# Second-layer sorted tiles: expert numbers read for four quads at once, and output products of high and low weights together, 256 columns wide

## The chip, the cores and the metric

The kernel runs on 1 core of one Trainium2 chip. The metric is the device time of one execution in microseconds (us).

## The reference

The input x has 4 batches of 1024 tokens of width 128. Two layers follow one another, each of an attention-like part and a mixture of experts, all added to x:

```
x = x + scan_layer(layernorm(x), W)                 # gated linear recurrence over the tokens
x = x + top1_experts(layernorm(x), 8 experts, 128 -> 512 -> 128, relu)
x = x + attention(layernorm(x), wq, wk, wv, wo)     # per batch, 1024 x 1024 scores
x = x + top4_experts(layernorm(x), 16 experts, 128 -> 256 -> 128, gelu)
```

The change is in the last one. Every token picks the four experts with the largest router probabilities; each gives gelu(t @ w1[e] + b1[e]) @ w2[e] + b2[e], and the four are added with their renormalised probabilities.

## The kernel before, in words

**Precision.** Every matmul operand is a high and a low float16 part; a product is the sum high x high, high x low and low x high, in float32 in PSUM.

**The second layer's experts.** Per batch b (4 of them) the 1024 x 4 picks are sorted by expert into 48 tiles of 128 rows (some of them filled up), and 4 tiles make a quad: 12 quads a batch, 48 in all. Quads run in one order over all batches, and each engine has its own program, in order, tied to the others by semaphores.

- GpSimd (POOL) first scatters each batch's normalised tokens into DRAM with 32 indirect DMAs (`dispatch`, L593), batch after batch, once the batch's positions are made (`r_pos`, L1238). Then it gathers each batch's results with 32 indirect DMAs (`collect`, L604), batch after batch: after all of the batch's quads are stored, and for b >= 2 after batch b - 2 was combined, since `stage_a` and `stage_b` alternate.
- SyncE (SP) loads each quad's rows, turned, with two DMA transposes (`rows_in`, L484) into four rotating buffers, and stores the quad's outputs (`rows_out`, L490) when the copy of the output sums has ended. In its loop stands rows_in(q), then rows_out(q - 3).
- TensorE, `quad1`: hidden1(q, 0), reading the four expert numbers of quad q + 1 into registers (`experts_of1`, L1493), output1(q - 1, 0), hidden1(q, 1), output1(q - 1, 1). A pair is two tiles. hidden1 is per tile and half of the 256 hidden columns three matmuls of 128 columns (L1357 to L1359) and one for the bias (L1513). output1 is per tile two times three matmuls (L1528 to L1530) and one for the bias (L1531), into bank 6 or 7, one bank a quad.
- ScalarE, `quad1`: per pair two Gelus of the same bank, to float32 (L726) and to float16 (L728).
- VectorE, `quad1`: per pair the low half, float32 less float16 (L1309). After both pairs `output1`: the copy of quad q - 1's four output tiles from PSUM to `ysb` (L1315). In quads 22 to 29, 32 to 39 and 40 to 47 then `combine` (L1322) of one token tile of batch 0, 1 and 2: four scaled additions of gathered rows. It waits for the gathers of tile pairs, eight at a time (L1319). `COMBINE_AT` sets the three numbers. Batch 3's eight tiles are combined after the last quad.

Batch 3's tokens are normalised, routed and sorted between quads 1 and 9 on ScalarE, VectorE and TensorE; its positions stand behind quad 8 on VectorE (L1340). The first layer's experts (`output`, L1442 to L1456, on TensorE; L1084 to L1091 on VectorE) already have 256 columns: the tile of weights `w2_parts` holds high and low side by side, and VectorE copies the low sums (L1089) and adds the high ones (L1091).

```
        def after(engine, semaphore, count):
            if not (isinstance(count, int) and count <= 0):
                engine.wait_ge(semaphore, count)
```

Of the kernel before, what the change touches and what calls it, by code (L numbers as in the profile page):

```python
# [13 lines left out]
ALU = mybir.AluOpType  # L14
# [8 lines left out]
P = 128  # L23
# [5 lines left out]
def build(nc, L0_attn_x, L0_attn_W, L0_ffn_Wr, L0_ffn_br, L0_ffn_ln_g, L0_ffn_ln_b, L0_ffn_W1, L0_ffn_b1,  # L29
# [4 lines left out]
    TB = 4  # L34
# [21 lines left out]
    SB = QB * TB  # L56
    Q1 = B * QB
    XS1 = 4
    COMBINE_AT = (22, 32, 40)


# [6 lines left out]
    with ExitStack() as ctx:  # L68
# [3 lines left out]
        def sem(name):  # L72
            return ctx.enter_context(nc.semaphore(name))

        ps = ctx.enter_context(nc.psum_tensor("ps", [P, 8, N], F32))
# [17 lines left out]
        c2_rows = sb("c2_rows", [P, D], F16)  # L93
# [71 lines left out]
        ysb = sb("ysb", [P, 2, N])  # L165
# [37 lines left out]
        h_hi, h_lo = h_parts[:, 0], h_parts[:, 1]  # L203
# [138 lines left out]
        gath1 = [[sem(f"gath1_{b}_{t}") for t in range(TB)] for b in range(2)]  # L342
        in_xs1 = [sem(f"in_xs1_{k}") for k in range(XS1)]
        y_st1 = [sem("y_st1_0"), sem("y_st1_1")]
        h1_mm = sem("h1_mm")
        gelu1 = sem("gelu1")
        lo1 = sem("lo1")
        y1_mm = sem("y1_mm")
        y1_cp = sem("y1_cp")
        yadd1 = sem("yadd1")  # L350

# [40 lines left out]
        def turn_bank(i, k):  # L392

            return i if k == 0 else i % 4

        def qk_bank(m):

            return 4 + m if m < 2 else m
# [13 lines left out]
        def _(sp):  # L412
# [73 lines left out]
            def rows_out(q):  # L486

                b, k = q // QB, q % QB
                sp.wait_ge(y1_cp, q + 1)
                sp.dma_start(ys1_dram[b][k * N:(k + 1) * N, :].rearrange("(t p) d -> p t d", p=P),  # L490
                             ysb[:, q % 2, :].rearrange("p (t d) -> p t d", t=TB)).then_inc(y_st1[q % 2], 16)

# [121 lines left out]
        def _(act):  # L614
# [22 lines left out]
            for i in range(-4, NB):  # L637
                j = i + 1
                if 0 <= j < NB:
                    h = j % 2  # L640
# [75 lines left out]
            for q in range(QUADS):  # L716
                quad(q, q % 2, next_features=q + 1 < QUADS)
                if 2 <= q < QUADS - 2:
                    scaled_weights(q - 2)

            def quad1(q, par):
                for pr in range(2):
                    buf = 2 * par + pr
                    act.wait_ge(h1_mm, q * 2 + pr + 1)
                    after(act, lo1, q * 2 + pr - 3)
                    nc.scalar.activation(h32[:, buf, :], ps[:, 2 + buf, :], ACT.Gelu, scale=1.0 / WS)  # L726
                    after(act, y1_mm, q - 1)
                    nc.scalar.activation(h_hi[:, buf, :], ps[:, 2 + buf, :], ACT.Gelu, scale=1.0 / WS).then_inc(gelu1, 1)  # L728

            act.wait_ge(pw_t, 1)  # L730
            nc.scalar.mul(pw_hi[:].rearrange("p n d -> p (n d)"), ps[:, 7, :], WS).then_inc(pw_hi_done, 1)
# [95 lines left out]
            def token_exp(b):  # L827

                act.wait_ge(r_shift, b + 1)
                nc.scalar.activation(e1[:], d1[:], ACT.Exp).then_inc(r_exp1, 1)  # L830
# [32 lines left out]
            for q in range(Q1):  # L863
                if q == 1:
                    token_deviations(B - 1)
                quad1(q, q % 2)
                if q in (1, 2):
                    token_normals(B - 1, q - 1)
                if q == 2:
                    token_high(B - 1)  # L870
                if q in (3, 4):
                    token_turned(B - 1, q - 3, 1)
                if q == 6:
                    token_exp(B - 1)


        @block.vector
        def _(dve):
# [26 lines left out]
            TT, TS, STT = nc.vector.tensor_tensor, nc.vector.tensor_scalar, nc.vector.scalar_tensor_tensor  # L905
# [54 lines left out]
            for i in range(NB + 1):  # L960
                if i < NB:
                    h = i % 2
# [156 lines left out]
            for g in range(G):  # L1119
                for b in range(g * B // G, (g + 1) * B // G):  # L1120
                    dve.wait_ge(gath[b], 16 * JT)
                    for t in range(b * JT, (b + 1) * JT):
                        ins = STT(out=x[:, t, :], in0=yg[:, t, :], scalar=gate[:, t:t + 1], in1=x[:, t, :], op0=ALU.mult, op1=ALU.add)  # L1123
# [180 lines left out]
            def quad1(q, par):  # L1304
                for pr in range(2):
                    buf = 2 * par + pr
                    dve.wait_ge(gelu1, q * 2 + pr + 1)
                    after(dve, y1_mm, q - 1)
                    TT(h_lo[:, buf, :], h32[:, buf, :], h_hi[:, buf, :], ALU.subtract).then_inc(lo1, 1)  # L1309

            def output1(q, par):

                dve.wait_ge(y1_mm, q + 1)
                after(dve, y_st1[par], 16 * (q // 2))
                nc.vector.tensor_copy(ysb[:, par, :], ps[:, 6 + par, :]).then_inc(y1_cp, 1)  # L1315

            def combine(b, t):

# [8 lines left out]

            for q in range(Q1):
                quad1(q, q % 2)
                if q > 0:  # L1330
                    output1(q - 1, 1 - q % 2)
                if q == 1:
                    token_scale(B - 1)
                if q == 3:
                    token_low(B - 1)
                    tile_experts(2)
                if q == 6:
                    token_top(B - 1, 1)
                if q == 8:
                    token_positions(B - 1, 1)  # L1340
                if q == 9:
                    tile_experts(3)
                for b in range(B - 1):
                    if 0 <= q - COMBINE_AT[b] < JT:
                        combine(b, q - COMBINE_AT[b])
            output1(Q1 - 1, 1)
            for t in range(JT):
                combine(B - 1, t)

# [2 lines left out]
        def _(pe):  # L1352
            mm = nc.tensor.matmul
# [46 lines left out]
            for i in range(NB + 1):  # L1400
# [90 lines left out]
            def experts_of1(tile, n):  # L1491

                return nc.values_load_multi_w_load_instructions(  # L1493
                    tex1[0:1, ds(tile, n)], (mybir.EngineType.PE,), min_val=0, max_val=E1 - 1,
                    skip_runtime_bounds_check_because="the sort's last step takes the minimum with E1 - 1 of a count")[1]

            def one_expert(tile):

                return sel1[:, tile:tile + 1].to_broadcast([P, P])
# [15 lines left out]

            def output1(q, pr, par, pair):
                buf = 2 * par + pr
                pe.wait_ge(lo1, q * 2 + pr + 1)
                if pr == 0:
                    after(pe, y1_cp, q - 1)  # L1520
                for i in range(2):
                    t = 2 * pr + i
                    o = ps[:, 6 + par, t * P:(t + 1) * P]
                    for c in range(NI1):
                        w = ds(pair[i] * NI1 + c, 1)
                        both = w2_parts[:, w].rearrange("p a h n -> p (a h n)")
                        cols = slice((i * NI1 + c) * P, (i * NI1 + c + 1) * P)
                        mm(o, h_hi[:, buf, cols], both[:, 0:P], start=c == 0, stop=False)  # L1528
                        mm(o, h_hi[:, buf, cols], both[:, P:2 * P], start=False, stop=False)  # L1529
                        mm(o, h_lo[:, buf, cols], both[:, 0:P], start=False, stop=False)  # L1530
                    ins = mm(o, one_expert(q * TB + t), c2_rows[:], start=False, stop=True)  # L1531
                if pr == 1:
                    ins.then_inc(y1_mm, 1)

            def quad1(q, par, before, experts):

                coming = None
                for pr in range(2):
                    hidden1(q, pr, par, experts[2 * pr:2 * pr + 2])
                    if pr == 0 and q + 1 < Q1:  # L1540
                        if q + 1 == 2 * QB:
                            pe.wait_ge(r_tex, 2 * B)
                        coming = experts_of1((q + 1) * TB, TB)
                    if q > 0:
                        output1(q - 1, pr, 1 - par, before[2 * pr:2 * pr + 2])
                return experts, coming

            def token_turn(b, half, bank):

# [26 lines left out]
            for n in range(4):  # L1576
                ins = nc.tensor.transpose(ps[:, 7, n * P:(n + 1) * P], pw_raw[:, n, :], ident[:])
# [110 lines left out]
            pe.wait_ge(x3_done, B)  # L1688
            pe.wait_ge(r_lgread, B - 1)
            pe.wait_ge(r_cntread, B - 1)  # L1690
            before, experts = None, experts_of1(0, TB)
            for q in range(Q1):
                before, experts = quad1(q, q % 2, before, experts)
                if q in (3, 4):
                    if q == 4:
                        pe.wait_ge(r_t32, 2 * B - 1)
                    token_turn(B - 1, q - 3, 1)
                if q == 5:
                    token_logits(B - 1, 1)
                if q == 7:  # L1700
                    pe.wait_ge(r_lgread, B)
                    token_ranks(B - 1, 1)
# [28 lines left out]
```

## Time and profile before

| | us |
|---|---|
| median of 3 runs | 767.34 (767.3 to 768.06) |
| profiled execution | 766.5 |
| its span | 764.6 |

| engine | busy us | share of span |
|---|---|---|
| TensorE matmul (PE) | 530.9 | 69% |
| TensorE weight load (PEld) | 409.1 | 54% |
| VectorE (DVE) | 508.4 | 66% |
| ScalarE (ACT) | 367.9 | 48% |
| GpSimd (POOL) | 364.3 | 48% |

The span is the time from the first to the last instruction of the profiled execution. Matmuls are pipelined: their durations overlap, so the rate is read from starts. Lines are those of the kernel before.

### The profile page before, as it was taken

How to read it: one execution, taken by the hardware profiler on the slowest of the kernel's cores; microseconds unless marked ns; L12 is line 12 of the kernel's file. 1: busy time of each engine (PE TensorE's matmuls, PEld its weight loads, DVE VectorE, ACT ScalarE, POOL GpSimd, SP SyncE). 2: the span in 40 equal slices, each digit the busy share in tenths (PEclk: the TensorE clock that was granted, in tenths of full speed). 3: DMA queues.
4: the chain of work that ended last, by engine and by line, in shares of the span. 5: the costliest groups of instructions: out<-in, count | busy, mean ns of one | idle time of the engine just before them, and what ended most of it. 6: DMA issues, size and time to landing. Idle time of an engine off the chain costs nothing.

```text
span 764.6 us, 17175 instructions
## 1 busy us (share of the span) xinstructions
PE 530.9 (69%) x5864; PEld 409.1 (54%) x5864; DVE 508.4 (66%) x1288; ACT 367.9 (48%) x666; POOL 364.3 (48%) x371
## 2 busy tenths in 40 slices
PE   2363731899992338898969773999999999999300
PEld 1231630799881014755537373777777777777200
DVE  4589984467667897869897947577444665666322
ACT  3573640366638148276765752855444444444100
POOL 4000047400706903122067677775777777276374
PEclk9785555899995579999989976999999999999755
DMA  8992004723321060000011151475778979587221
GB/s 241 406 420 114 1 29 138 235 57 85 108 61 55 14 219 1 2 1 2 1 39 50 38 105 49 98 167 132 161 158 157 152 169 193 130 181 154 90 65 51
DMA packets 122911, 86.58 MB, mean 113 GB/s; under 512 B 60400, under 2 KB 110272, under 8 KB 122832
## 3 DMA queue, kind: packets, MB, share of 16 engines
q1 hardware_dynamic: 112592, 64.49, 31.0%
q0 software_dynamic: 10240, 20.99, 11.3%
q8 instruction: 55, 0.90, 0.5%
q14 instruction: 24, 0.20, 0.1%
HBM read 26.72 MB, written 46.14 MB: 95 GB/s over the span
## 4 chain that ended last, share of the span: by engine, by line
PE 38%; DVE 26%; issue 12%; POOL 10%; ACT 9%; DMA 5%; POOLq 0%; SPq 0%; ACTq 0%; DVEq 0%
PE ps L1357 4%; POOL stage_b L604 4%; DVE h_parts L1266 4%; PE ps L1359 4%; DMA xs_t<-xs_scratch 4%; PE ps L1358 3%; PE ps L1529 3%; DVE ysb L1315 3%; PE ps L1366 3%; ACT h_parts L728 3%; PE ps L1528 3%; PE ps L1452 2%; PE ps L1623 2%; DVE x L1123 2%; POOL xs_scratch L558 2%
## 5 line engine op out<-in xcount | busy, mean ns | idle before, releaser
L1309 DVE TENSOR_TENSOR h_parts<-h,h_parts 128x512 f16<-128x512 f32 x96 | 65.9, 690 | 92.4 <-ACT h_parts L728 69.0
L726 ACT ACTIVATE h<-ps 128x512 f32<-128x512 f32 x96 | 57.3, 597 | 121.5 <-PE ps L1513 112.2
L1528 PE MATMUL ps<-w_parts,h_parts 128*128 x384 | 85.1, 225 | 16.8 <-DVE ysb L1315 12.5
L1357 PE MATMUL ps<-wB,w_hi 128*128 128x128 f16 x384 | 87.5, 228 | 7.7 <-DVE rank L1233 4.6
L1529 PE MATMUL ps<-w_parts,h_parts 128*128 x384 | 87.2, 227 | 0.3
L1358 PE MATMUL ps<-wB,w_hi 128*128 128x128 f16 x384 | 86.0, 224 | 0.0
L1359 PE MATMUL ps<-wB,w_lo 128*128 128x128 f16 x384 | 86.0, 224 | 0.0
L1513 PE MATMUL ps<-sel,c_rows 128*128 128x128 f16 x384 | 85.0, 221 | 0.0
L1530 PE MATMUL ps<-w_parts,h_parts 128*128 x384 | 84.0, 219 | 0.0
L604 POOL DMA_INDIRECT stage_a<-ys_scratch,pos x64 | 63.0, 985 | 31.6 <-issue 31.6
L604 POOL DMA_INDIRECT stage_b<-ys_scratch,pos x64 | 61.3, 957 | 33.2 <-issue 33.2
L565 POOL DMA_INDIRECT h_parts<-ys_scratch,pos x32 | 30.8, 962 | 75.8 <-DMA ys_scratch<-ysb 66.7
L558 POOL DMA_INDIRECT xs_scratch<-h,pos x16 | 17.0, 1064 | 98.9 <-DVE pos L1040 94.3
L728 ACT ACTIVATE h_parts<-ps 128x512 f16<-128x512 f32 x96 | 56.9, 593 | 0.0
L1100 DVE SCALAR_TENSOR_TENSOR s_lo<-ps,s_hi 128x512 f16<-128x512 f32 x48 | 33.0, 690 | 33.0 <-ACT s_hi L699 32.3
L593 POOL DMA_INDIRECT xs_scratch<-s_hi,pos x32 | 34.2, 1069 | 43.4 <-DVE pos L1238 34.0
L1623 PE MATMUL ps<-v_hi,stage_b 128*128 128x130 f16 x256 | 48.7, 230 | 7.5 <-DVE h_parts L1266 7.5
L1528 PEld LDWEIGHTS ps<-w_parts,h_parts 128*128 128x128 f16 x384 | 36.9, 96 | 29.7 <-issue 25.2
L699 ACT ACTIVATE s_hi<-ps 128x512 f16<-128x512 f32 x48 | 28.6, 596 | 44.4 <-PE ps L1439 44.1
L1624 PE MATMUL ps<-v_lo,stage_b 128*128 128x130 f16 x256 | 48.7, 228 | 0.0
L1625 PE MATMUL ps<-v_hi,h_parts 128*128 128x130 f16 x256 | 48.6, 228 | 0.0
L1322 DVE SCALAR_TENSOR_TENSOR x<-stage_b,gate,x 128x128 f32<-128x128 f32 x64 | 22.2, 353 | 37.5 <-DMA stage_b<-ys_scratch,pos 35.8
(287 smaller groups left out, 1975.2 us busy)
## 6 DMA issues: line engine op xcount, KB each, us to landing
xs_scratch<-ysb SPq DMA_DIRECT2D x30, 512.0 KB, 10.5
ys_scratch<-ysb SPq DMA_DIRECT2D x60, 256.0 KB, 2.4
xs_t<-xs_scratch SPq DMA_DIRECT2D x12, 256.0 KB, 3.1
x<-in_L_attn_x_dram SPq DMA_DIRECT2D x4, 512.0 KB, 6.1
stage_a<-in_L_ffn_W_dram SPq DMA_DIRECT2D x1, 2048.0 KB, 8.5
stage_b<-in_L_ffn_W_dram SPq DMA_DIRECT2D x1, 2048.0 KB, 14.8
stage_a<-in_L_ffn_w_dram SPq DMA_DIRECT2D x1, 2048.0 KB, 10.5
stage_b<-in_L_ffn_w_dram SPq DMA_DIRECT2D x1, 2048.0 KB, 16.5
```

The costliest lines, as they stand in the source:

```text
L604: nc.gpsimd.indirect_dma_start(yg1[b % 2][:, t, k, :], None, ys1_dram[b], bass.IndirectOffsetOnAxis(pos1[:, b, t * K1 + k:t * K1 + k + 1], ...
L726: nc.scalar.activation(h32[:, buf, :], ps[:, 2 + buf, :], ACT.Gelu, scale=1.0 / WS)
L728: nc.scalar.activation(h_hi[:, buf, :], ps[:, 2 + buf, :], ACT.Gelu, scale=1.0 / WS).then_inc(gelu1, 1)
L1309: TT(h_lo[:, buf, :], h32[:, buf, :], h_hi[:, buf, :], ALU.subtract).then_inc(lo1, 1)
L1357: mm(out, a[0], b[0], start=True, stop=False)
L1358: mm(out, a[0], b[1], start=False, stop=False)
L1359: return mm(out, a[1], b[0], start=False, stop=last)
L1513: ins = mm(o, c1_rows[:, c * P:(c + 1) * P], one_expert(q * TB + t), start=False, stop=True)
L1528: mm(o, h_hi[:, buf, cols], both[:, 0:P], start=c == 0, stop=False)
L1529: mm(o, h_hi[:, buf, cols], both[:, P:2 * P], start=False, stop=False)
L1530: mm(o, h_lo[:, buf, cols], both[:, 0:P], start=False, stop=False)
L1623: mm(o, ph, v_hi[:, kt, :], start=kt == 0, stop=False)
```

## The change

Expert numbers: before the loop TensorE loads quad 0's four, and those of quads 1 to 3; then, where its list is empty, sixteen for four quads. Outputs: the high activations meet both weight parts in one matmul of 256 columns, so that a tile has 256 columns of sums, a pair a bank, and the banks rotate over 6, 7 and 0. ScalarE copies a pair's low sums to `ysb`, behind its Gelus of the pair of the same number in the next quad; VectorE adds the high sums there. Waits are counted by pairs.

```
@@ -56,6 +56,7 @@
     SB = QB * TB
     Q1 = B * QB
     XS1 = 4
+    AT_ONCE = 4
     COMBINE_AT = (22, 32, 40)
 
 
@@ -346,6 +347,7 @@
         gelu1 = sem("gelu1")
         lo1 = sem("lo1")
         y1_mm = sem("y1_mm")
+        y1_low = sem("y1_low")
         y1_cp = sem("y1_cp")
         yadd1 = sem("yadd1")
 
@@ -392,6 +394,10 @@
         def turn_bank(i, k):
 
             return i if k == 0 else i % 4
+
+        def out_bank(n):
+
+            return (6, 7, 0)[n % 3]
 
         def qk_bank(m):
 
@@ -486,7 +492,7 @@
             def rows_out(q):
 
                 b, k = q // QB, q % QB
-                sp.wait_ge(y1_cp, q + 1)
+                sp.wait_ge(y1_cp, 2 * (q + 1))
                 sp.dma_start(ys1_dram[b][k * N:(k + 1) * N, :].rearrange("(t p) d -> p t d", p=P),
                              ysb[:, q % 2, :].rearrange("p (t d) -> p t d", t=TB)).then_inc(y_st1[q % 2], 16)
 
@@ -718,14 +724,25 @@
                 if 2 <= q < QUADS - 2:
                     scaled_weights(q - 2)
 
+            def low_sums(q, pr):
+
+                n = 2 * q + pr
+                act.wait_ge(y1_mm, n + 1)
+                if pr == 0:
+                    after(act, y_st1[q % 2], 16 * (q // 2))
+                nc.scalar.copy(ysb[:, q % 2, pr * 2 * P:(pr + 1) * 2 * P].rearrange("p (t n) -> p t n", t=2),
+                               ps[:, out_bank(n), :].rearrange("p (t h n) -> p t h n", t=2, h=2)[:, :, 1]).then_inc(y1_low, 1)
+
             def quad1(q, par):
                 for pr in range(2):
                     buf = 2 * par + pr
                     act.wait_ge(h1_mm, q * 2 + pr + 1)
                     after(act, lo1, q * 2 + pr - 3)
                     nc.scalar.activation(h32[:, buf, :], ps[:, 2 + buf, :], ACT.Gelu, scale=1.0 / WS)
-                    after(act, y1_mm, q - 1)
+                    after(act, y1_mm, q * 2 + pr - 3)
                     nc.scalar.activation(h_hi[:, buf, :], ps[:, 2 + buf, :], ACT.Gelu, scale=1.0 / WS).then_inc(gelu1, 1)
+                    if q > 0:
+                        low_sums(q - 1, pr)
 
             act.wait_ge(pw_t, 1)
             nc.scalar.mul(pw_hi[:].rearrange("p n d -> p (n d)"), ps[:, 7, :], WS).then_inc(pw_hi_done, 1)
@@ -872,6 +889,8 @@
                     token_turned(B - 1, q - 3, 1)
                 if q == 6:
                     token_exp(B - 1)
+            for pr in range(2):
+                low_sums(Q1 - 1, pr)
 
 
         @block.vector
@@ -1305,14 +1324,17 @@
                 for pr in range(2):
                     buf = 2 * par + pr
                     dve.wait_ge(gelu1, q * 2 + pr + 1)
-                    after(dve, y1_mm, q - 1)
+                    after(dve, y1_mm, q * 2 + pr - 3)
                     TT(h_lo[:, buf, :], h32[:, buf, :], h_hi[:, buf, :], ALU.subtract).then_inc(lo1, 1)
-
-            def output1(q, par):
-
-                dve.wait_ge(y1_mm, q + 1)
-                after(dve, y_st1[par], 16 * (q // 2))
-                nc.vector.tensor_copy(ysb[:, par, :], ps[:, 6 + par, :]).then_inc(y1_cp, 1)
+                    if q > 0:
+                        output1(q - 1, pr)
+
+            def output1(q, pr):
+
+                n = 2 * q + pr
+                dve.wait_ge(y1_low, n + 1)
+                y = ysb[:, q % 2, pr * 2 * P:(pr + 1) * 2 * P].rearrange("p (t n) -> p t n", t=2)
+                TT(y, ps[:, out_bank(n), :].rearrange("p (t h n) -> p t h n", t=2, h=2)[:, :, 0], y, ALU.add).then_inc(y1_cp, 1)
 
             def combine(b, t):
 
@@ -1327,8 +1349,6 @@
 
             for q in range(Q1):
                 quad1(q, q % 2)
-                if q > 0:
-                    output1(q - 1, 1 - q % 2)
                 if q == 1:
                     token_scale(B - 1)
                 if q == 3:
@@ -1343,7 +1363,8 @@
                 for b in range(B - 1):
                     if 0 <= q - COMBINE_AT[b] < JT:
                         combine(b, q - COMBINE_AT[b])
-            output1(Q1 - 1, 1)
+            for pr in range(2):
+                output1(Q1 - 1, pr)
             for t in range(JT):
                 combine(B - 1, t)
 
@@ -1515,24 +1536,22 @@
 
             def output1(q, pr, par, pair):
                 buf = 2 * par + pr
-                pe.wait_ge(lo1, q * 2 + pr + 1)
-                if pr == 0:
-                    after(pe, y1_cp, q - 1)
+                n = 2 * q + pr
+                pe.wait_ge(lo1, n + 1)
+                after(pe, y1_cp, n - 2)
                 for i in range(2):
                     t = 2 * pr + i
-                    o = ps[:, 6 + par, t * P:(t + 1) * P]
+                    o = ps[:, out_bank(n), i * 2 * P:(i + 1) * 2 * P]
                     for c in range(NI1):
                         w = ds(pair[i] * NI1 + c, 1)
                         both = w2_parts[:, w].rearrange("p a h n -> p (a h n)")
                         cols = slice((i * NI1 + c) * P, (i * NI1 + c + 1) * P)
-                        mm(o, h_hi[:, buf, cols], both[:, 0:P], start=c == 0, stop=False)
-                        mm(o, h_hi[:, buf, cols], both[:, P:2 * P], start=False, stop=False)
-                        mm(o, h_lo[:, buf, cols], both[:, 0:P], start=False, stop=False)
-                    ins = mm(o, one_expert(q * TB + t), c2_rows[:], start=False, stop=True)
-                if pr == 1:
-                    ins.then_inc(y1_mm, 1)
-
-            def quad1(q, par, before, experts):
+                        mm(o, h_hi[:, buf, cols], both, start=c == 0, stop=False)
+                        mm(o[:, 0:P], h_lo[:, buf, cols], both[:, 0:P], start=False, stop=False)
+                    ins = mm(o[:, 0:P], one_expert(q * TB + t), c2_rows[:], start=False, stop=True)
+                ins.then_inc(y1_mm, 1)
+
+            def quad1(q, par, before, experts, more):
 
                 coming = None
                 for pr in range(2):
@@ -1540,10 +1559,12 @@
                     if pr == 0 and q + 1 < Q1:
                         if q + 1 == 2 * QB:
                             pe.wait_ge(r_tex, 2 * B)
-                        coming = experts_of1((q + 1) * TB, TB)
+                        if not more:
+                            more = experts_of1((q + 1) * TB, AT_ONCE * TB)
+                        coming, more = more[:TB], more[TB:]
                     if q > 0:
                         output1(q - 1, pr, 1 - par, before[2 * pr:2 * pr + 2])
-                return experts, coming
+                return experts, coming, more
 
             def token_turn(b, half, bank):
 
@@ -1688,9 +1709,9 @@
             pe.wait_ge(x3_done, B)
             pe.wait_ge(r_lgread, B - 1)
             pe.wait_ge(r_cntread, B - 1)
-            before, experts = None, experts_of1(0, TB)
+            before, experts, more = None, experts_of1(0, TB), experts_of1(TB, (AT_ONCE - 1) * TB)
             for q in range(Q1):
-                before, experts = quad1(q, q % 2, before, experts)
+                before, experts, more = quad1(q, q % 2, before, experts, more)
                 if q in (3, 4):
                     if q == 4:
                         pe.wait_ge(r_t32, 2 * B - 1)
```

## Rows read from the trace of the kernel before

**Rows 1.** The instructions of single lines, L1315 and L1091: durations in ns, first and last start.

```profile
L1315 DVE COPY ysb<-ps x48: 678/684/685, 486.1 to 713.8; 128x512 f32<-128x512 f32 x48
...
L1091 DVE TENSOR_TENSOR ysb<-ps,ysb x24: 423/425/426, 141.1 to 228.3; 128x256 f32<-128x256 f32 x24
```

**Rows 2.** Timeline of POOL: start, us, line, op, idle before.

```profile
526.23 0.97 POOL L593 DMA_INDIRECT xs_scratch<-xT_lo,pos  x1 [6.32 <-DVE pos L1238]
...
568.92 0.97 POOL L604 DMA_INDIRECT stage_a<-ys_scratch,pos  x1 [0.30 <-issue]
...
610.17 0.94 POOL L604 DMA_INDIRECT stage_b<-ys_scratch,pos  x1 [0.30 <-issue]
...
649.41 0.94 POOL L604 DMA_INDIRECT stage_b<-ys_scratch,pos  x1 [0.30 <-issue]
662.73 0.94 POOL L604 DMA_INDIRECT stage_a<-ys_scratch,pos  x1 [12.38 <-issue]
...
717.73 0.94 POOL L604 DMA_INDIRECT stage_b<-ys_scratch,pos  x1 [14.02 <-issue]
```

**Rows 3.** The chain that ended last: start, us, what.

```profile
712.51 2.40 DMA ys_scratch<-ysb
...
756.77 2.43 DMA stage_b<-ys_scratch,pos
```

**Rows 4.** Timeline of TensorE over one quad, first matmul of each pair.

```profile
639.93 0.23 PE L1528 MATMUL ps<-w_parts,h_parts 128*128 x1 [0.34 <-DVE ysb L1315]
...
641.13 0.22 PE L1357 MATMUL ps<-wB,w_hi 128*128 128x128 f16 x1
...
642.15 0.23 PE L1528 MATMUL ps<-w_parts,h_parts 128*128 x1
...
643.32 0.23 PE L1357 MATMUL ps<-wA,w_hi 128*128 128x128 f16 x1
...
644.27 0.22 PE L1513 MATMUL ps<-sel,c_rows 128*128 128x128 f16 x1
644.83 0.23 PE L1528 MATMUL ps<-w_parts,h_parts 128*128 x1 [0.34 <-DVE ysb L1315]
```

**Rows 5.** Windows: busy us (instructions), granted clock, DMA share, GB/s.

```profile
569.00:610.10 41.10, 38.14 (x512) 30.91 (x510) 21.52 (x42) 18.45 (x34) 31.42 (x32) 1.00 0.90 157
610.10:650.60 40.50, 37.11 (x497) 30.02 (x495) 24.93 (x52) 18.45 (x34) 30.73 (x32) 1.00 0.84 177
650.60:662.70 12.10, 11.34 (x156) 9.29 (x154) 7.47 (x17) 5.22 (x10) 0.00 (x0) 1.00 0.53 128
```

**Rows 6.** Timeline of TensorE in the first layer's experts.

```profile
177.04 0.27 PE L1452 MATMUL ps<-w_parts,s_hi 128*128 x1
177.15 0.22 PE L1453 MATMUL ps<-w_parts,s_lo 128*128 x1
177.20 0.27 PE L1452 MATMUL ps<-w_parts,s_hi 128*128 x1
```

**Rows 7.** The instructions that read the tile of expert numbers, durations in ns.

```profile
L1493 PEldq TENSOR_LOAD <-tex x48: 328/332/365, 475.3 to 702.7; - x48
```

**Rows 8.** Groups by line and form, 470 to 730: busy us, mean ns, idle before.

```profile
L1309 DVE TENSOR_TENSOR h_parts<-h,h_parts 128x512 f16<-128x512 f32 x96 | 65.9, 690 | 92.4 <-ACT h_parts L728 69.0 <-PE ps L1531 15.4 <-issue 7.8
...
L726 ACT ACTIVATE h<-ps 128x512 f32<-128x512 f32 x96 | 57.3, 597 | 121.5 <-PE ps L1513 112.2 <-issue 9.2
L728 ACT ACTIVATE h_parts<-ps 128x512 f16<-128x512 f32 x96 | 56.9, 593 | 0.0
...
L1322 DVE SCALAR_TENSOR_TENSOR x<-stage_a,gate,x 128x128 f32<-128x128 f32 x64 | 22.5, 352 | 1.7
```

**Rows 9.** Timeline of SP's queue.

```profile
644.77 0.38 SPq L490 DMA_DIRECT2D ys_scratch<-ysb  x1
645.27 2.47 SPq L484 DMA_TRANSPOSE wB<-xs_scratch  x2
```

**Rows 10.** Timeline of VectorE: the first combine of batch 0.

```profile
591.10 1.51 DVE L1322 SCALAR_TENSOR_TENSOR x<-stage_a,gate,x 128x128 f32<-128x128 f32 x4
```

More of the change, by code:

```diff
@@ L58, in build @@
     XS1 = 4
+    AT_ONCE = 4
     COMBINE_AT = (22, 32, 40)
@@ L348, in build @@
         y1_mm = sem("y1_mm")
+        y1_low = sem("y1_low")
         y1_cp = sem("y1_cp")
@@ L394, in turn_bank, with out_bank @@
             return i if k == 0 else i % 4
+        def out_bank(n):
+            return (6, 7, 0)[n % 3]
         def qk_bank(m):
@@ L488, in rows_out @@
                 b, k = q // QB, q % QB
-                sp.wait_ge(y1_cp, q + 1)
+                sp.wait_ge(y1_cp, 2 * (q + 1))
                 sp.dma_start(ys1_dram[b][k * N:(k + 1) * N, :].rearrange("(t p) d -> p t d", p=P),
@@ L719, in _, with low_sums @@
                     scaled_weights(q - 2)
+            def low_sums(q, pr):
+                n = 2 * q + pr
+                act.wait_ge(y1_mm, n + 1)
+                if pr == 0:
+                    after(act, y_st1[q % 2], 16 * (q // 2))
+                nc.scalar.copy(ysb[:, q % 2, pr * 2 * P:(pr + 1) * 2 * P].rearrange("p (t n) -> p t n", t=2),
+                               ps[:, out_bank(n), :].rearrange("p (t h n) -> p t h n", t=2, h=2)[:, :, 1]).then_inc(y1_low, 1)
             def quad1(q, par):
@@ L726, in quad1 @@
                     nc.scalar.activation(h32[:, buf, :], ps[:, 2 + buf, :], ACT.Gelu, scale=1.0 / WS)
-                    after(act, y1_mm, q - 1)
+                    after(act, y1_mm, q * 2 + pr - 3)
                     nc.scalar.activation(h_hi[:, buf, :], ps[:, 2 + buf, :], ACT.Gelu, scale=1.0 / WS).then_inc(gelu1, 1)
+                    if q > 0:
+                        low_sums(q - 1, pr)
             act.wait_ge(pw_t, 1)
@@ L874, in _ @@
                     token_exp(B - 1)
+            for pr in range(2):
+                low_sums(Q1 - 1, pr)
         @block.vector
@@ L1307, in quad1, with output1 @@
                     dve.wait_ge(gelu1, q * 2 + pr + 1)
-                    after(dve, y1_mm, q - 1)
+                    after(dve, y1_mm, q * 2 + pr - 3)
                     TT(h_lo[:, buf, :], h32[:, buf, :], h_hi[:, buf, :], ALU.subtract).then_inc(lo1, 1)
[L1311 to L1315, printed above, removed]
+                    if q > 0:
+                        output1(q - 1, pr)
+            def output1(q, pr):
+                n = 2 * q + pr
+                dve.wait_ge(y1_low, n + 1)
+                y = ysb[:, q % 2, pr * 2 * P:(pr + 1) * 2 * P].rearrange("p (t n) -> p t n", t=2)
+                TT(y, ps[:, out_bank(n), :].rearrange("p (t h n) -> p t h n", t=2, h=2)[:, :, 0], y, ALU.add).then_inc(y1_cp, 1)
             def combine(b, t):
@@ L1329, in _ @@
                 quad1(q, q % 2)
-                if q > 0:
-                    output1(q - 1, 1 - q % 2)
                 if q == 1:
@@ L1345, in _ @@
                         combine(b, q - COMBINE_AT[b])
-            output1(Q1 - 1, 1)
+            for pr in range(2):
+                output1(Q1 - 1, pr)
             for t in range(JT):
@@ L1517, in output1 @@
                 buf = 2 * par + pr
-                pe.wait_ge(lo1, q * 2 + pr + 1)
-                if pr == 0:
-                    after(pe, y1_cp, q - 1)
+                n = 2 * q + pr
+                pe.wait_ge(lo1, n + 1)
+                after(pe, y1_cp, n - 2)
                 for i in range(2):
                     t = 2 * pr + i
-                    o = ps[:, 6 + par, t * P:(t + 1) * P]
+                    o = ps[:, out_bank(n), i * 2 * P:(i + 1) * 2 * P]
                     for c in range(NI1):
@@ L1527, in output1, with quad1 @@
                         cols = slice((i * NI1 + c) * P, (i * NI1 + c + 1) * P)
[L1528 to L1535, printed above, removed]
+                        mm(o, h_hi[:, buf, cols], both, start=c == 0, stop=False)
+                        mm(o[:, 0:P], h_lo[:, buf, cols], both[:, 0:P], start=False, stop=False)
+                    ins = mm(o[:, 0:P], one_expert(q * TB + t), c2_rows[:], start=False, stop=True)
+                ins.then_inc(y1_mm, 1)
+            def quad1(q, par, before, experts, more):
                 coming = None
@@ L1542, in quad1 @@
                             pe.wait_ge(r_tex, 2 * B)
-                        coming = experts_of1((q + 1) * TB, TB)
+                        if not more:
+                            more = experts_of1((q + 1) * TB, AT_ONCE * TB)
+                        coming, more = more[:TB], more[TB:]
                     if q > 0:
                         output1(q - 1, pr, 1 - par, before[2 * pr:2 * pr + 2])
-                return experts, coming
+                return experts, coming, more
             def token_turn(b, half, bank):
@@ L1690, in _ @@
             pe.wait_ge(r_cntread, B - 1)
-            before, experts = None, experts_of1(0, TB)
+            before, experts, more = None, experts_of1(0, TB), experts_of1(TB, (AT_ONCE - 1) * TB)
             for q in range(Q1):
-                before, experts = quad1(q, q % 2, before, experts)
+                before, experts, more = quad1(q, q % 2, before, experts, more)
                 if q in (3, 4):
```

## The prediction, made before the changed kernel ran

> **What bounds the kernel now.** I read the page first, then one line's instructions, the timeline of POOL's queue, TensorE over one quad, the groups by line and the windows. Times are us from the start of the profiled execution.
>
> The stage touched starts near 476 and runs for 48 quads. Its 48 copies of output sums, one a quad, start from 486.1 to 713.8 [rows 1]: a quad takes 227.7/47 = 4.84. But the run doesn't end there. Batch 3's 32 gathers start on POOL at 717.73 [rows 2], the last starts at 756.77 and lands 2.43 later [rows 3], and sums and stores end the span at 764.6: a tail of 46.9 that no part of the change touches. The question is when the last batch's gathers may start, and two chains meet there: the quads, and POOL's own queue.
>
> POOL works in order: it scatters four batches, then gathers four. Batch 3's scatters start at 526.23 after 6.3 of waiting for their positions (made behind quad 8), batch 0's gathers follow at 568.92 and batch 1's at 610.17 without a gap; only then has POOL room, 12.4 before batch 2's and 14.0 before batch 3's [rows 2]. Each gap holds the 0.3 that stands between any two. So were the quads free, POOL alone would give back 6.3 + 12.1 + 13.7 = 32; more is worth nothing. A third chain cuts it further (the combines, below).
>
> **Wide products.** A quad on TensorE is two output and two hidden pairs [rows 4]: output 639.93 to 641.13 = 1.20 and 642.15 to 643.32 = 1.17; hidden 641.13 to 642.15 = 1.02 for 16 matmuls (0.064 each). The granted clock is 1.00, the 2.4 GHz level [rows 5]. An output pair has 14 matmuls of 128 columns; after, 4 of 256 and 6 of 128, the same columns with four weight loads fewer. The first layer has this very form: 0.11 from the wide one to the narrow, 0.05 to the next [rows 6]. So 4 x 0.11 + 6 x 0.055 = 0.77, and 0.80 with the register arithmetic of a new expert. Saved: 1.20 + 1.17 - 1.60 = 0.77 a quad; between 0 and 0.83, the rate of rows 6 with nothing added.
>
> The Trainium skill (TensorE: Matmul & The Clock Gate, Back-to-back issue gap) has 81 ns a matmul sustained at 128 columns and 131 ns at 512; with 98 ns at 256, an estimate halfway by columns, the saving would be 0.5 a quad and the time some 748. The trace doesn't agree at 128: the hidden pair shows 64 ns.
>
> **Expert numbers.** One load of four takes 0.33 [rows 7], inside the 0.50 that TensorE lacks between the last hidden matmul (644.27 + 0.06) and the output one at 644.83 [rows 4]. Of 48 loads 13 are left. No row shows a load of sixteen: between 0.33 (a fixed delay; 35 x 0.33/48 = 0.24 a quad saved) and four times that (nothing saved). I take the first, since it is one instruction of the same kind. TensorE alone then needs 4.84 - 0.77 - 0.24 = 3.8 a quad.
>
> **Low sums on ScalarE, additions on VectorE.** The copy of 0.68 becomes two of 256 columns on ScalarE (between half of 0.593 and all of it [rows 8]; 0.4 taken) and two additions of 0.425 on VectorE, timed in the first layer [rows 1]. ScalarE: 2 x (0.597 + 0.593) + 0.8 = 3.2 a quad. VectorE: 2 x 0.69 + 0.85 + 4 x 0.352 = 3.6 in a quad with a combine [rows 8]. Both fit into 3.8, narrowly. Behind ScalarE's new wait for the output sums stands the next Gelu; the sums are done 0.8 after the hidden pair and the two Gelus before the wait take 1.2, so they cover it. TensorE's wait for a free bank looks back three pairs and is met a pair early; bank 0, the third, has no other use in this stage.
>
> **ysb and SP.** The wait for the store of two quads earlier moves from the end of VectorE's quad to the front of ScalarE's, some 3 earlier. A store lands in 2.40 [rows 3], so nothing waits at that price. SP issues a store at 644.77 and two transposes until 647.74 [rows 9], 4.4 after its quad began at 643.32 [rows 4], for the quad that begins two later; the addition stands about where the copy stood. No row shows a transpose landing: it takes between the store's 2.4 and 2 x 4.84 - 4.4 = 5.3, for TensorE waits for no rows today. That asks for 3.4 to 4.84 a quad. DMA's share is 0.53 without gathers and 0.84 to 0.90 with them [rows 5], so landings won't shorten. I take 3.8, nearer the store, and so **4.1 a quad**.
>
> **The combines.** Here most of it goes. VectorE adds batch 0's tiles, one a quad, from quad 22, batch 1's from 32, batch 2's from 40; these places stay. Each second tile waits for eight more gathers, 8 x 41.25/32 = 10.3 of POOL [rows 2] whatever TensorE does, or 5.15 a quad. Today the first eight are in at 568.92 + 7 x 1.29 + 2.43 = 580.4 and used at 591.10 [rows 10]: 10.7 to spare. At 4.1 that point comes 22 x 0.74 = 16 earlier and batch 0's gathers 4.5, so the spare is gone. VectorE works in order: behind its wait stand the low halves for TensorE and the additions that free its banks. Quads 24 to 29, and 40 to 47 again, go at POOL's pace.
>
> **The sum.** Batch 3's positions come earlier by what quads 0 to 8 save: 9 x 0.74 = 6.6, but there VectorE and ScalarE carry token work and table loads too, and POOL can use 6.3. I take 4.5 (from 1 to 6.3). Batch 0's gathers then start at 564.4, batch 1's 41.25 and batch 2's another 40.5 later: 646.2, POOL never idle (quad 35 is stored by about 641). Batch 2's last eight, used in quad 46, are in 756.77 - 717.73 + 2.43 = 41.5 later: 687.7. Behind them VectorE has two combines, two low halves and four additions, 2 x 1.5 + 2 x 0.69 + 4 x 0.425 = 6.1: 693.8. The copy ended at 713.8 + 0.7 before, 3.2 ahead of batch 3's gathers, so these start at 697.0, 20.7 earlier. In slack: 12.1 whole, 4.1 of 13.7, 4.5 in front. The span falls from 764.6 to 743.9. The profiled execution took 766.5, 1.9 outside the span, and the median of the runs is 0.8 above it. **Forecast: 746.5.**
>
> The quad hardly matters: at 3.8 or 4.4 the gathers still set the end. Above some 4.45 TensorE does.
>
> **Rivals.**
>
> (a) **Transfers hold the quads** (20 in 100). Faster quads ask for more at once, while gathers already take the share to 0.90: transposes land late, or ScalarE waits for ysb. For it: 0.53 against 0.90 [rows 5]. Against: TensorE waits for no rows now. At 4.6 a quad the last sums come 48 x 0.24 = 11.5 earlier (756); at 4.75, 4 (763).
> The Trainium skill (DMA: Bandwidth & Descriptors, Issuing engines are not separate DMA queues) says that transfers from all issuing engines run on the same 16 DMA engines and interleave; by that rule this rival is what happens, and the trace agrees so far as the share rises with the gathers.
>
> (b) **POOL back to back** (4 in 100): all 32 gained, 735. Against it: quad 46's combine stands ahead of the last sums in VectorE's order. It needs gathers faster than 1.29.
>
> (c) **It doesn't do what it says** (3 in 100): the load of sixteen costs four times 0.33 and a wide product as much as two; 767.
>
> (d) **Slower** (5 in 100): ScalarE's wait for the store stands ahead of each quad's second Gelu. From the addition to that wait are two quads less 3, so it decides from landings of 2 x 4.84 - 3 = 6.7 (2.40 now). At 7.2 a quad takes 5.1, and 48 x 0.25 = 12 are lost: 779.
>
> **How the numbers follow.** The forecast's case has 68 in 100 and runs from 744.7 (6.3 in front) to 750 (1 in front). Only (b) lies below it; upwards the range takes in the better half of (a), and the landing's bounds: 743.5 to 757. About 0.2% (1.5) is what a measurement of this kernel can tell from no change. Faster: 68 + 4 + 19 of (a) = 91. Within: (c) and 1 of (a) = 4. Slower: 5.
>
> **What the profile after would show.** POOL without a gap before batch 2's gathers and with some 10 before batch 3's. VectorE's combines waiting for "DMA stage_a" and "DMA stage_b" in quads 24 to 28 and 40 to 46, several us each. A wide output matmul followed by the next after 0.11. 13 tensor loads of 0.33. Quads of about 4.1 where no combine waits. Wrong would be: the gap before batch 2's gathers still there (then (a), if TensorE or ScalarE wait for DMA); a load of over 1; batch 0's gathers later than 568; or batch 3's straight behind batch 2's (b).

## The result, and the profile after

The changed kernel took 762.55 us against 768.08 us, medians of ten runs each; the ratio is 0.992 (0.9905 to 0.9941). It is faster by 0.8%, where 2.7% were forecast: 5.5 us in place of 20.8. The predicted 746.5 and its range to 757 both lie below it.

The profiled execution, the fastest of the ten (759.29 us), has a span of 757.4 us. The timeline of POOL after, with the rows that answer to [rows 2]:

```profile
526.56 0.96 POOL L599 DMA_INDIRECT xs_scratch<-xT_lo,pos  x1 [6.25 <-DVE pos L1257]
...
572.32 1.25 POOL L610 DMA_INDIRECT stage_a<-ys_scratch,pos  x1 [0.30 <-DMA ys_scratch<-ysb]
...
616.18 0.94 POOL L610 DMA_INDIRECT stage_b<-ys_scratch,pos  x1 [0.30 <-issue]
...
657.88 0.94 POOL L610 DMA_INDIRECT stage_a<-ys_scratch,pos  x1 [0.30 <-issue]
...
710.66 0.94 POOL L610 DMA_INDIRECT stage_b<-ys_scratch,pos  x1 [11.49 <-issue]
```

The shape is the one forecast. Of the pauses of POOL, the 12.4 before batch 2's gathers are gone, and 11.5 are left before batch 3's where 14.0 stood. But batch 3's scatters start at 526.56, not 4.5 earlier than 526.23, and from there to batch 2's gathers POOL takes 131.3 without a pause, where the stretches of before add up to 42.7 + 41.25 + 40.5 = 124.4. (Stretches are taken here from the first start of one batch to the first start of the next, with the pause of 0.3 at the end; the expectations' 42.4, 40.9 and 42.7 leave it out.)

Where a stretch is counted from the first quad, it is counted from TensorE's first matmul of the stage, before and after:

```profile
475.77 0.29 PE L1357 MATMUL ps<-wB,w_hi 128*128 128x128 f16 x1 [4.61 <-DVE rank L1233]
```

```profile
477.77 0.28 PE L1378 MATMUL ps<-wB,w_hi 128*128 128x128 f16 x1 [5.51 <-issue]
```

The waits of the stage (who waited for whom: us, times, longest):

```profile
PEld ps L1549 <- issue: 39.1, 25, 3.5
DVE x L1344 <- DMA stage_a<-ys_scratch,pos: 30.2, 8, 6.5
ACT ysb L733 <- PE ps L1551: 29.0, 20, 4.1
...
PE ps L1549 <- DVE h_parts L1328: 24.8, 14, 3.3
...
PE ps L1378 <- DMA wA<-xs_scratch: 6.6, 7, 1.9
PE ps L1549 <- DVE ysb L1337: 6.5, 6, 1.7
...
PE ps L1378 <- DMA wB<-xs_scratch: 1.3, 2, 0.8
```

L1344 is the combine: it waits 30.2 for gathers into `stage_a`, in batch 0's quads (18.0) and batch 2's (12.2), where before it waited for none until the end. Batch 1's, from `stage_b`, wait for nothing. TensorE waits 24.8 for low halves: 7.1 of that lies in the first nine quads, behind VectorE's token work, and most of the rest behind the combines. It also waits 7.9 for the rows that the transposes bring, which is new too.

The expert numbers (instructions that read the tile, ns), against [rows 7], and the costliest forms of the stage, against [rows 8]:

```profile
L1514 PEldq TENSOR_LOAD <-tex x13: 332/1117/1627, 476.4 to 676.3; - x13
```

```profile
L1549 PE MATMUL ps<-w_parts,h_parts 128*128 x384 | 83.6, 283 | 34.9 <-DVE h_parts L1328 24.8 <-DVE ysb L1337 6.5 <-issue 3.6
L1328 DVE TENSOR_TENSOR h_parts<-h,h_parts 128x512 f16<-128x512 f32 x96 | 66.3, 691 | 47.6 <-ACT h_parts L743 43.9 <-PE ps L1551 2.4 <-issue 1.0
...
L1337 DVE TENSOR_TENSOR ysb<-ps,ysb 128x256 f32<-128x256 f32 x96 | 40.1, 418 | 2.5 <-ACT ysb L733 2.2
L733 ACT COPY ysb<-ps 128x256 f32<-128x256 f32 x96 | 36.5, 380 | 31.4 <-PE ps L1551 29.0 <-DMA ys_scratch<-ysb 1.2 <-issue 1.0
```

A load of sixteen takes 1.1 us in the median of the thirteen loads, not 0.33: it goes up with the numbers read. The copy of 256 columns on ScalarE is 0.38 and the addition 0.42, as taken.

### The profile page after: what moved, and what is told of

Read it like the earlier page. It is cut to its first block and busy times, and to the rows that moved or that the text cites. A ratio compares the mean times of both kernels' runs of the same rounds, so it can differ in the third digit from the quotient of the medians.

```text
span 757.4 us, 16168 instructions
## 1 busy us (share of the span) xinstructions
PE 498.3 (66%) x5469; PEld 396.8 (52%) x5480; DVE 510.9 (67%) x1336; ACT 396.3 (52%) x762; POOL 369.8 (49%) x371
## 5 line engine op out<-in xcount | busy, mean ns | idle before, releaser
L1549 PE MATMUL ps<-w_parts,h_parts 128*128 x384 | 83.6, 283 | 34.9 <-DVE h_parts L1328 24.8
L1328 DVE TENSOR_TENSOR h_parts<-h,h_parts 128x512 f16<-128x512 f32 x96 | 66.3, 691 | 47.6 <-ACT h_parts L743 43.9
L1550 PE MATMUL ps<-w_parts,h_parts 128*128 x384 | 76.9, 225 | 0.0
L610 POOL DMA_INDIRECT stage_a<-ys_scratch,pos x64 | 65.9, 1030 | 19.5 <-issue 19.2
L1549 PEld LDWEIGHTS ps<-w_parts,h_parts 128*128 128x128 f16 x384 | 38.4, 100 | 45.8 <-issue 39.1
L733 ACT COPY ysb<-ps 128x256 f32<-128x256 f32 x96 | 36.5, 380 | 31.4 <-PE ps L1551 29.0
L705 ACT ACTIVATE s_hi<-ps 128x512 f16<-128x512 f32 x48 | 28.6, 596 | 42.5 <-PE ps L1460 42.1
L1378 PE MATMUL ps<-wA,w_hi 128*128 128x128 f16 x192 | 43.6, 227 | 6.7 <-DMA wA<-xs_scratch 6.6
## 6 DMA issues: line engine op xcount, KB each, us to landing
xs_scratch<-ysb SPq DMA_DIRECT2D x30, 512.0 KB, 10.8
```

Source lines behind the costliest of these rows:

```text
L610: nc.gpsimd.indirect_dma_start(yg1[b % 2][:, t, k, :], None, ys1_dram[b], bass.IndirectOffsetOnAxis(pos1[:, b, t * K1 + k:t * K1 + k + 1], ...
L1378: mm(out, a[0], b[0], start=True, stop=False)
L1549: mm(o, h_hi[:, buf, cols], both, start=c == 0, stop=False)
L1550: mm(o[:, 0:P], h_lo[:, buf, cols], both[:, 0:P], start=False, stop=False)
```

## The experiments

All kernels of one group ran on one chip with the kernel before.

**The changed kernel again.** No edit.

> The changed kernel once more, for a second trace of it and as the measure for the runs beside it. Theory: POOL's queue sets the end, with the combines of batch 2 behind it. So the second trace has again no gap before batch 2's gathers, some 11 us before batch 3's, combines that wait for gathers from quad 24 on, and batch 3's scatters within 1 us of 526. The ratio to the kernel before is 0.990 to 0.994. Rival: the quads set it, held by the transposes; then a trace in which POOL's pace differs by some us from 43.9 and 41.7 us a batch ends at the same time.

762.16 us, ratio 0.992 (0.990 to 0.994). The second trace has the same gaps (0.3 and 10.8) and POOL takes 131.5 from 529.08 to batch 2's gathers. So the slower POOL is the kernel's. Only the scatters' start left the 1 us expected: it follows the first quad, which begins at 477.8 in the first trace and at 480.3 here.

**The kernel before again.** No edit.

> The kernel before once more, for a second trace of it. It tells how much of the later start of the first quad (475.8 us in the first trace of before, 477.8 and 480.3 in the two of the changed kernel, 478.1 with the loads alone) is chance. If the change has no part in it: 477 to 481 us here too. If the change delays it: 475 to 477 us. The POOL stretches of batch 3's scatters and of batch 0's gathers take 42.4 and 40.9 us again, within 0.7 us, if POOL's pace is the kernel's and not the run's.

769.68 us. The first quad begins at 480.1, against 475.8 in the first trace: most of that shift is chance. The pace of POOL is not: scatters 530.57 to 573.05 = 42.5, and 40.8 for batch 0's gathers. Counted from the first quad, the two traces of before last 288.8 and 289.8 and the two of after 279.6 and 279.7, so the stage itself gained 9.6. Of that 0.9 is given back ahead of it: TensorE stands idle for 5.51 before the first quad and not 4.61 (the load of twelve numbers, below).

**Each part alone.**

```
-    AT_ONCE = 4          +    AT_ONCE = 1          # wide products alone
```

> Only the wide products; expert numbers are read four at a time, every quad. Theory (POOL's queue and the combines set the end): the quads are still under 4.5 us where no combine waits, so nothing changes against the changed kernel, 761 to 765 us, and the gap before batch 2's gathers is still under 1 us. Rival (the quads set the end): 0.17 us a quad are lost again, that is 8 us, and it is as slow as the kernel before.

760.51 us, ratio 0.989 (0.985 to 0.992): as fast as with both parts, with the same 10.9 before batch 3's gathers and none before batch 2's. The wide products carry the whole change. But not by the same way: counted from the first quad, batch 3's scatters start at 50.8 here, no earlier than before the change, and POOL then takes 127.8 to batch 2's gathers, against 131.3 with both parts. From quad 10 to 22 a quad takes 4.05 on average here and 4.0 with both, but here nearly all take 3.8 to 4.1, where with both most take 3.5 and those with a load 4.7 to 5.9. So with the loads of sixteen the front is 2 shorter and POOL's stretches are 3.5 longer, by one trace of this kernel.

```
+    AT_ONCE = 4          # on the kernel before, with the lists of registers of the change; products 128 wide
```

> Only the expert numbers read for four quads at once, on the kernel before. A load of sixteen took 1.1 to 1.2 us in the changed kernel and four loads of four 1.33 us, each with some 0.17 us around it: 0.7 us saved in four quads, 8 us in 48. In the kernel before, the quads set both POOL gaps (12.4 and 14.0 us), so by the theory they give all 8: 760 us, and both gaps shrink, to some 6 and 12 us. Rival (a load of sixteen stops TensorE for as long as four loads): 767 us, quads of 4.84 us on average.

764.57 us, ratio 0.995 (0.993 to 0.997): half of the 8 expected, from gaps of 7.4 and 12.0, and the gap before batch 3's scatters grew to 7.3. Three quads of 4.4 to 4.5 are followed by one of 5.7, 4.77 on average where 4.87 stood: 0.4 saved in four quads, not 0.7.

**Batch 2's combines behind the last quad.**

```
-    COMBINE_AT = (22, 32, 40)
+    COMBINE_AT = (22, 32, 48)
...
+            for t in range(JT):
+                combine(B - 2, t)
             for t in range(JT):
                 combine(B - 1, t)
```

> The changed kernel with batch 2's eight combines moved behind the last quad; VectorE does them while batch 3's rows are gathered, where it is idle. Theory: the last quads wait for no gathers, the last sums come about when POOL ends batch 2's gathers, the 11.5 us gap before batch 3's shrinks to 0 to 3 us, and the run takes 751 to 755 us. Rival (the transposes hold the quads anyway): the gap stays above 8 us and the time at 760 us or more.

752.81 us, ratio 0.980 (0.978 to 0.982), as the theory had it. The timeline of POOL in this run:

```profile
527.77 0.97 POOL L599 DMA_INDIRECT xs_scratch<-xT_lo,pos  x1 [6.29 <-DVE pos L1257]
...
704.23 0.94 POOL L610 DMA_INDIRECT stage_b<-ys_scratch,pos  x1 [1.17 <-issue]
```

The last gap falls from 11.5 to 1.2: it was the combines of batch 2 in VectorE's order that held the last quads.

**The same move on the kernel before.**

> The kernel before with batch 2's combines behind the last quad, nothing else. Theory: they wait for nothing there, the quads set both gaps of POOL, and only the one combine between the last two quads and the last copy leaves the path: 766 to 768 us, the gap before batch 3's gathers at 12 us or more. Rival (the place of the combines is worth 10 us by itself, as in the changed kernel): 758 us.

770.35 us, ratio 1.001 (0.999 to 1.0025): no change, with gaps of 12.4 and 13.8. The place of these combines cost nothing until the quads came fast enough to reach them early. The 1.5 us expected to leave the path isn't seen either.

**Transposes one quad earlier** (on the late2 kernel).

```
-            for q in range(Q1 + 3):
+            for q in range(Q1 + 4):
                 if q < Q1:
                     rows_in(q)
-                if q >= 3:
-                    rows_out(q - 3)
+                if q >= 4:
+                    rows_out(q - 4)
```

> The changed kernel with batch 2's combines behind the last quad, and with each quad's outputs stored one quad later in SP's order, so that the transposes are issued one quad earlier. Theory: with batch 2's combines gone from the quads, POOL's queue alone sets the end, so TensorE stops waiting for rows (8.7 us in the run without this step, then under 2 us) and the time stays within 2 us of the 752.8 us. Rival: the transposes set the end, and the time falls by the 8 us that TensorE waits, to 745 us.

754.50 us, ratio 0.980 (0.977 to 0.983), the same as without. TensorE's waits for rows are gone from the list, and what they cost turned up on POOL: the scatters take 529.31 to 577.80 = 48.5, against 46.1. POOL has no pause left from batch 3's scatters to the end. So here the transposes did hold quads, but not the end; with the combines in their old place this was not run.

**POOL beside VectorE.** On the kernel before; the added instructions write a tile that nothing reads.

```
                     dve.wait_ge(gelu1, q * 2 + pr + 1)
                     after(dve, y1_mm, q - 1)
+                    if 10 <= q < 22:
+                        n = 2 * (q - 10) + pr
+                        after(dve, spared, n - 3)
+                        TT(qk_room[:, (n % 4) * N:(n % 4 + 1) * N], h32[:, buf, :], h_hi[:, buf, :], ALU.subtract).then_inc(spared, 1)
                     TT(h_lo[:, buf, :], h32[:, buf, :], h_hi[:, buf, :], ALU.subtract).then_inc(lo1, 1)
```

> The kernel before, in which VectorE makes each low half twice in quads 10 to 21, the first time into a tile that nothing reads. It adds 24 instructions of 0.69 us to VectorE and no transfer. Theory: POOL's indirect DMAs take longer when one starts beside VectorE's low half, and not because the transfers are denser; then batch 3's scatters (quads 10 to 18) take 2 us or more longer than the 42.4 us of before, while the quads stay under 5.0 us. Rival (DMA's own load makes POOL slower): 42.4 us again, within 0.7 us.

The timeline of POOL with each low half made twice:

```profile
527.96 0.97 POOL L594 DMA_INDIRECT xs_scratch<-xT_lo,pos  x1 [6.33 <-DVE pos L1239]
...
573.14 1.16 POOL L605 DMA_INDIRECT stage_a<-ys_scratch,pos  x1 [0.30 <-DMA ys_scratch<-ysb]
...
664.37 0.94 POOL L605 DMA_INDIRECT stage_a<-ys_scratch,pos  x1 [8.51 <-issue]
...
719.63 0.95 POOL L605 DMA_INDIRECT stage_b<-ys_scratch,pos  x1 [14.97 <-issue]
```

45.2 against 42.7 and 42.5, with not one transfer more and quads of 4.87 as before. 768.91 us, ratio 0.999 (0.997 to 1.001): the gap of 12.4 before batch 2's gathers took it up, as 8.5. Where that gap is gone, as after the change, a slower POOL has nothing to hide in. How this looks in the changed kernel (timeline of POOL, then of VectorE, in the same 8 us):

```profile
555.71 1.49 POOL L599 DMA_INDIRECT xs_scratch<-xT_lo,pos  x1 [0.30 <-issue]
557.50 1.36 POOL L599 DMA_INDIRECT xs_scratch<-xT_lo,pos  x1 [0.30 <-issue]
559.16 1.47 POOL L599 DMA_INDIRECT xs_scratch<-xT_lo,pos  x1 [0.30 <-issue]
560.94 1.44 POOL L599 DMA_INDIRECT xs_scratch<-xT_lo,pos  x1 [0.30 <-issue]
```

```profile
555.66 0.69 DVE L1328 TENSOR_TENSOR h_parts<-h,h_parts 128x512 f16<-128x512 f32 x1 [0.76 <-ACT h_parts L743]
556.27 0.42 DVE L1337 TENSOR_TENSOR ysb<-ps,ysb 128x256 f32<-128x256 f32 x1
557.32 0.69 DVE L1328 TENSOR_TENSOR h_parts<-h,h_parts 128x512 f16<-128x512 f32 x1 [0.64 <-ACT h_parts L743]
557.93 0.42 DVE L1337 TENSOR_TENSOR ysb<-ps,ysb 128x256 f32<-128x256 f32 x1
559.10 0.69 DVE L1328 TENSOR_TENSOR h_parts<-h,h_parts 128x512 f16<-128x512 f32 x1 [0.75 <-ACT h_parts L743]
559.71 0.42 DVE L1337 TENSOR_TENSOR ysb<-ps,ysb 128x256 f32<-128x256 f32 x1
560.84 0.69 DVE L1328 TENSOR_TENSOR h_parts<-h,h_parts 128x512 f16<-128x512 f32 x1 [0.71 <-ACT h_parts L743]
```

Each indirect DMA on POOL starts within 0.2 behind a low half on VectorE (L1328), and takes 1.4 to 1.5 in place of 0.97. With the pause of 0.3 that is 1.75, just the rhythm of the pairs at 3.5 a quad, so the next one meets the next pair. In the 192 scatters and gathers from batch 2's scatters on, 26 took over 1.2 us after the change and 14 before. Those of the three stretches to batch 2's gathers take 101.9 together after and 95.0 before, with the same pauses: that is the whole 6.9.

Of the pair, it is the low half. The kernel before has no addition, and this low half has no other instruction of VectorE near it (POOL, then VectorE):

```profile
558.09 1.47 POOL L593 DMA_INDIRECT xs_scratch<-xT_lo,pos  x1 [0.30 <-issue]
```

```profile
558.03 0.69 DVE L1309 TENSOR_TENSOR h_parts<-h,h_parts 128x512 f16<-128x512 f32 x1 [0.93 <-ACT h_parts L728]
560.72 0.69 DVE L1309 TENSOR_TENSOR h_parts<-h,h_parts 128x512 f16<-128x512 f32 x1 [2.00 <-PE ps L1531]
```

After the change 28 of the 192 start within 0.3 behind the start of a low half, where before it was 12, and 24 and 11 of these take over 1.2. The other two of the 26 start just behind a step of VectorE's tile experts (L1267, 0.95 us). Another 19 start within 0.4 behind an addition with no low half beside them, and all take 0.94 to 0.97. What counts is which comes first: a scatter or gather that is under way when the low half starts takes 1.07 at most in the first trace of either kernel.

**The front.** Batch 2's combines late, and the tile experts of batches 2 and 3 moved:

```
                 if q == 3:
                     token_low(B - 1)
+                if q == 12:
                     tile_experts(2)
...
-                if q == 9:
+                if q == 14:
                     tile_experts(3)
```

> The changed kernel with batch 2's combines behind the last quad, and with VectorE's 2.5 us of tile experts for batches 2 and 3 moved from quads 3 and 9 to quads 12 and 14. Theory: in quads 0 to 9 TensorE waits for low halves behind VectorE's token work (7.1 us against 2.3 us in the kernel before); without the step in quad 3 batch 3's scatters start 1 to 2.5 us earlier after the first quad (48.5 us before this step), and since POOL's queue sets the end, the run is as much faster: 750 to 752 us. Rival (the front doesn't depend on VectorE): 48.5 us and 752.8 us again.

752.80 us, ratio 0.977 (0.975 to 0.980), the same as late2 and not the 750 to 752 expected. The trace has the forecast step: batch 3's scatters start 46.8 after the first quad, not 48.8. The times scatter from 749 to 757, so the 2 us are seen in the trace and not resolved in the median: as a gain in time they are not shown.

**All that helps, with the small loads.** The late2_experts kernel with `AT_ONCE = 1`.

> Wide products, batch 2's combines behind the last quad, the tile experts of batches 2 and 3 in quads 12 and 14, and expert numbers read four at a time as before the change. Theory: POOL's queue sets the end, and its pace suffers where VectorE's low halves come in bursts 1.75 us apart, as they do when three quads of 3.5 us follow one load of sixteen. With a load in every quad they come evenly, at 3.9 to 4.0 us a quad, and batch 3's scatters took 42.7 us with the wide products alone against 45 to 46 us with both parts. So the stretches of POOL from there to batch 3's gathers shrink by 3 to 5 us and the run takes 747 to 750 us. Rival (fewer loads are worth their 0.17 us a quad): 2 to 6 us slower than the 752.8 us with the loads of sixteen.

747.19 us, ratio 0.971 (0.969 to 0.974), 22 us faster than the kernel before and, across groups, about 15 faster than the changed one: the fastest here. The loads of sixteen were a loss in it. Batch 3's scatters take 43.3, and to batch 2's gathers POOL takes 128.3 in place of late2_experts' 132.1; 3.3 of that comes back as a pause before batch 3's gathers, so POOL's queue is a bit ahead of the quads again:

```profile
525.58 0.97 POOL L599 DMA_INDIRECT xs_scratch<-xT_lo,pos  x1 [4.51 <-DVE pos L1257]
...
568.92 0.97 POOL L610 DMA_INDIRECT stage_a<-ys_scratch,pos  x1 [0.30 <-DMA ys_scratch<-ysb]
...
698.25 0.94 POOL L610 DMA_INDIRECT stage_b<-ys_scratch,pos  x1 [3.56 <-issue]
```

## Why the prediction was wrong

The direction and the chain were right, the size was not. The sum took 20.7 from the first trace; the trace after gives 7.2. The step that failed is the sum's "POOL never idle" at the pace of before: never idle it was, but slower. Step by step:

- **The sum, POOL's pace.** The step that failed most. It carried 1.29 per indirect DMA over from the trace of before ("POOL never idle", 41.25 and 40.5 a batch). Measured to batch 2's gathers: 131.3 and 131.5 in place of 124.4, so 7.0 of 12.1 were given back. The low_twice run shows the mechanism: the pace depends on what VectorE does beside it, and at faster quads more scatters and gathers start just behind a low half. That the pace would hold under faster quads was an assumption with no row for it, and the first trace spoke against it: 14 of its own 192 took over 1.2.
- **The sum, the front.** 4.5 taken (1 to 6.3). Counted from the first quad, batch 3's scatters start at 48.8 against 50.5: 1.7, near the lower bound. (The 6.3 that POOL could use was 6.0, as that gap too holds the 0.3.) The prediction named VectorE's token work and still took most of the saving. In quads 1 to 9 TensorE waits 7.1 for low halves behind that work (the waits of 482 to 522), against 2.3 before. The late2_experts run, which moves VectorE's tile experts of 2.5 us away from quads 3 and 9, took 2.0 of it back. The load of twelve numbers, 0.84, stands ahead of the first quad and was not in the sum.
- **The combines.** Right as a mechanism: late2 removes batch 2's waits and 9 us with them. From batch 2's gathers to batch 3's 50.8 were computed and 52.8 measured. VectorE's work behind the last wait is as computed (701.33 to 707.58 = 6.25, against 6.1); the last gather comes late: it starts 40.1 after the first, not 39.0, and is waited for until 3.4 after its start, not 2.4. The waits for `stage_b` that were forecast beside it did not come.
- **Expert numbers.** Mis-sized, near the bound that was set aside: 1.12 for sixteen, a load of over 1 as named among the signs of being wrong. Four loads of four are 1.33, so 0.2 of load and the waits around three of them are saved in four quads. Alone it is worth 4 us; together with the wide products nothing that the times show, and in the best kernel it costs.
- **Wide products.** Right: L1549 to L1550 is 0.11, quads without a load mostly take 3.4 to 3.6 and with one 4.7 to 5.9, waits for rows included; from quad 9 to 22 the mean is 4.09, where 4.1 was taken.
- **Rival (a), transfers hold the quads.** Partly true, and without effect on the end where that was tried: TensorE waits 7.9 for rows, and late2_prefetch, on the kernel with the combines moved, removes such waits at no gain. The loss of POOL's pace is another thing, since low_twice has it without a transfer more. The Trainium skill's rule (DMA: Bandwidth & Descriptors, Issuing engines are not separate DMA queues), that transfers from all issuing engines run on the same 16 DMA engines, could bear on the late rows alone; no run here shows that it is their cause.
- **The tail** is 46.7, where 46.9 was taken.

Of the 13.5 between 20.7 and 7.2, 6.9 is POOL's pace, 2.8 the front, 0.9 the load of twelve, 2.0 the last stretch and 1.1 the rest of the later start of the first quad, which varies by over 4 us between executions; the tail takes 0.2 off. The medians (5.5 and 6.8 us) are still 2 to 3 short of the 8.7 that the two traces of each give from the first quad; that remainder I could not assign. Why a low half holds up POOL, and the addition doesn't, is open too: the runs show that it does and by how much.

## What to carry to other kernels

When the last engine to run is a queue of its own, a faster engine before it is worth at most that queue's idle gaps; look at once for work placed by counts (here combines at fixed quads), which a faster pace turns into waits, and move it behind the end. Don't carry a duration of POOL's indirect DMAs over to a denser VectorE. And look at the rhythm beside the mean: at 4.0 a quad in either kernel, quads nearly all alike cost POOL less than quads of 3.5 with one of 5 or more between them.

## What the runs showed of the hardware that was not expected

- TensorE's load of registers from a tile takes 0.332 us for four numbers, 0.843 for twelve and 1.11 to 1.24 for sixteen (one of the eleven took 1.63): some 0.064 for each beyond four.
- A scatter or gather on POOL takes 0.94 to 0.97 us with VectorE idle. Just behind the start of one of VectorE's low halves (0.69 us, float32 in, float16 out) it takes longer: 1.47 at 0.06 behind it, 1.25 to 1.32 at 0.2 to 0.3, 0.94 to 0.96 at 0.5 (trace of the kernel before).
- TensorE's granted clock, 1.00 in the windows of [rows 5], falls to the 1.2 GHz level (0.50) for some us at a time after the change, for one at 610.95, when a wait of 2.11 for a low half behind a combine had ended at 609.72. What this costs was not measured. The windows of the changed kernel, a long one with 0.91 and one inside it:

```profile
598.00:634.00 36.00, 28.82 (x373) 26.21 (x374) 22.96 (x55) 19.58 (x43) 27.77 (x28) 0.91 0.78 159
...
612.00:613.00 1.00, 1.00 (x8) 0.85 (x7) 1.00 (x3) 1.00 (x2) 0.88 (x1) 0.50 0.87 227
```
